# Rows leave the projection unscaled; their roots are made by VectorE once per routing batch

### What does this kernel compute?

```python
x = layernorm(x + attn(x))                        # attn ends in: x_gated @ out_proj_w.T + out_proj_b
# ffn(x):
h = (x - mu) / sqrt(var + 1e-5) * ln_gamma + ln_beta
shared_out = silu(h @ sw1.T) @ sw2.T
probs = softmax(h @ router_w.T)
top_prob, top_idx = max(probs), argmax(probs)
routed_out = (expert top_idx of h) * top_prob
x = layernorm(x + shared_out + routed_out)
```

### Which lines change?

PE, ACT, DVE and POOL change their order and their share of the work:

- ACT copies rows and logits of a whole block unscaled out of the banks, one instruction each (`leave_bank`); only the rows' copy stands before DVE's statistics, which now read the copied rows.
- DVE makes the roots once per routing batch by a bit shift and three Newton steps (`batch_root`, 16 operations), scales the batch's logits, and writes the factor into a new, 132nd element of each row.
- POOL makes no roots any more: its two power operations are gone and it only sorts and scatters.
- In the sorted stage ACT scales each loaded page in place by that element, eight pages ahead (`scale_page`); the transpose waits for it.
- At the passage, the first `down` goes before the last block's release, the last batch's count is moved from position 1 to 4, its exponentials from 1 to 5, and its routing steps pause for positions 0.75 to 2 and then go two to a slot.

```diff
-ROW = DM + 3
+ROW = DM + 4
...
 def project(k):
...
-        pe.wait_ge(S["c_z"], TB * (k - 1))
+        pe.wait_ge(S["c_z"], k - 1)
         pe.wait_ge(S["c_lg"], k - 1)
...
 def turn(g):
...
-        pe.wait_ge(S[f"d_in{j % ZS}"], 16 * (j // ZS + 1))
+        pe.wait_ge(S["d_z"], j + 1)
...
 for j in range(NPOS + 2):
     if j == 2:
-        pe.wait_ge(S["c_z"], NT)
+        down(0)
+        pe.wait_ge(S["c_z"], NBLK)
         pe.wait_ge(S["c_lg"], NBLK)
...
-    if j == 1:
+    if j >= 3:
+        down(j - 2)
+    if j == 4:
         count(NB - 1)
-    if j >= 2:
-        down(j - 2)
...
-def normalise(k):
-    act.wait_ge(S["c_lg"], k + 1)
+def leave_bank(k):
+    act.wait_ge(S["c_out"], k + 1)
...
-    for j in range(TB):
-        t = TB * k + j
-        af(z_rows[:, t, 0:DM], out_tile(k, j), ACT.Copy, scale=kk[:, t:t + 1]).then_inc(S["c_z"], 1)
+    cols = slice(TB * k, TB * (k + 1))
+    at = 1024 + 1024 * (k % 2)
+    raw = banks[:, at:at + 1024].rearrange("p (n x) -> p n x", n=2)[:, :, 0:2 * XW]\
+        .rearrange("p n (j w) -> p n j w", j=2)
+    af(z_rows[:, cols, 0:DM].rearrange("p (n j) w -> p n j w", n=2), raw[:, :, :, 0:DM], ACT.Copy)\
+        .then_inc(S["c_z"], 1)
+    af(logits[:, :, cols].rearrange("p e (n j) -> p n j e", n=2), raw[:, :, :, DM:XW], ACT.Copy)\
+        .then_inc(S["c_lg"], 1)
...
+def scale_page(j):
+    act.wait_ge(S[f"d_in{j % ZS}"], 16 * (j // ZS + 1))
+    af(zs[j % ZN][:, 0:DM], zs[j % ZN][:, 0:DM], ACT.Copy, scale=zs[j % ZN][:, DM + 3:DM + 4]).then_inc(S["d_z"], 1)
...
+    if k == NBLK - 2:
+        for j in range(LOAD):
+            scale_page(j)
...
+leave_bank(NBLK - 1)
+for j in range(LOAD, 2 * LOAD):
+    scale_page(j)
...
-    if j == 1:
+    if j == 5:
         exponentials(NB - 1)
...
+    if j + 2 * LOAD < NPOS:
+        scale_page(j + 2 * LOAD)
...
+def batch_root(b, s):
+    t0, t1 = R_TILE[b], R_TILE[b + 1]
+    n = t1 - t0
+    lg = logits[:, :, t0:t1]
+    x, h, y, t = (ap[:, 0:2 * n] for ap in (rt_x, rt_h, rt_y, rt_t))
+    dve.wait_ge(S["r_dve"], n_r[0])
+    if s == 0:
+        dve.wait_ge(S["c_ag"], t1)
+        r(v.tensor_scalar(x[:, 0:n], mv[:, t0:t1, 1], 1.0 + EPS, EPS * EPS, ALU.mult, ALU.add))
+        r(v.tensor_scalar(x[:, n:2 * n], mv[:, t0:t1, 1], EPS, None, ALU.add))
+    elif s == 1:
+        r(v.tensor_scalar(h.bitcast(I32), x.bitcast(I32), 1, None, ALU.arith_shift_right))
+    elif s == 2:
+        r(v.tensor_scalar(y.bitcast(I32), h.bitcast(I32), -1.0, float(0x5f3759df), ALU.mult, ALU.add))
+    elif s < 12 and s % 3 == 0:
+        r(v.tensor_tensor(h, x, y, ALU.mult))
+    elif s < 12 and s % 3 == 1:
+        r(v.scalar_tensor_tensor(out=t, in0=h, scalar=-0.5, in1=y, op0=ALU.mult, op1=ALU.mult))
+    elif s < 12:
+        r(v.scalar_tensor_tensor(out=y, in0=t, scalar=1.5, in1=y, op0=ALU.add, op1=ALU.mult))
+    elif s == 12:
+        dve.wait_ge(S["c_lg"], R_BLK[b + 1])
+        r(v.tensor_tensor(lg, lg, over_e(y[:, 0:n], n), ALU.mult))
+        r(v.tensor_tensor(t[:, 0:n], x[:, 0:n], y[:, 0:n], ALU.mult))
+        r(v.tensor_copy(z_rows[:, t0:t1, DM + 3], y[:, 0:n]))
...
 def moments(k):
-    dve.wait_ge(S["c_out"], k + 1)
+    dve.wait_ge(S["c_z"], k + 1)
     for j in range(TB):
-        v.bn_stats(stats[k % 2][:, j, :], out_pair(k, j // 2)[:, j % 2, 0:DM]).then_inc(S["c_st"], 1)
-        beside(k, 1 + j)
+        v.bn_stats(stats[k % 2][:, j, :], z_rows[:, TB * k + j, 0:DM]).then_inc(S["c_st"], 1)
+        beside(k, 3 + j)
...
-    v.tensor_scalar(var_a[k % 2][:, :], mv[:, TB * k:TB * (k + 1), 1], 1.0 + EPS, EPS * EPS, ALU.mult,
-                    ALU.add).then_inc(S["c_u"], 1)
...
-def shift_and_logits(k):
-    dve.wait_ge(S["c_k"], k + 1)
...
 for k in range(NBLK):
     if k + 1 < NBLK:
         gate_mul(k + 1)
     beside(k, 0)
+    for h in range(NH):
+        if k + 3 < NBLK:
+            gather(k + 3, h)
+        beside(k, 1 + h)
...
     moments(k)
-    if k + 3 < NBLK:
-        gather(k + 3, 0)
-    beside(k, 10)
-    if k + 3 < NBLK:
-        gather(k + 3, 1)
-    beside(k, 11)
-    shift_and_logits(k)
...
-for stage in range(6):
-    route(NB - 1, stage)
+for stage in range(ROOT_STAGES):
+    batch_root(NB - 1, stage)
 def in_between(j, m):
-    stage = 6 + 4 * j + m
-    if stage <= 27:
+    slot_at = 4 * j + m
+    if slot_at < 3:
+        stages = range(2 * slot_at, 2 * slot_at + 2)
+    elif slot_at >= 8:
+        stages = range(2 * slot_at - 10, min(2 * slot_at - 8, 28))
+    else:
+        stages = ()
+    for stage in stages:
         route(NB - 1, stage)
...
-for k in range(NBLK):
-    root(k)
-    if k == WC:
-        row_numbers()
-    for b in range(NB - 1):
-        if k == R_BLK[b + 1]:
-            widths(b)
-    if 7 <= k < 12:
-        sort_rows(0, 4 * (k - 7), 4 * (k - 6))
-    elif 12 <= k < NBLK - 1:
-        sort_rows(1, 3 * (k - 12), 3 * (k - 11))
+row_numbers()
+for b in range(NB):
+    sort_rows(b, 0, TB * ROUTE[b])
...
-sort_rows(1, 9, 20)
-widths(2)
-sort_rows(2, 0, 24)
```

More of the change, by code:

```diff
@@ L138, in build @@
         mv = sb("mv", [P, NT, 2])
-        var_a = [sb(f"var_a{r}", [P, TB]) for r in range(2)]
-        kk = sb("kk", [P, NT])
         mv_d = [late[:, 1504 + 16 * r:1520 + 16 * r].rearrange("p (m s) -> p m s", s=2) for r in range(NRING)]
@@ L143, in build @@
         stats_d = late[:, 1320:1344].rearrange("p (m s) -> p m s", m=LOAD)
-        half_neg = sb("half_neg", [P, TB])
-        half_pos = sb("half_pos", [P, MAXT])
         w_taps = late[:, 512:1024]
@@ L212, in part @@
             return scratch[:, 1024 + at:1024 + at + width]
-        mx, best, posf, total, ratio = (part(24 * m, 24) for m in range(5))
+        mx, best, posf, total = (part(24 * m, 24) for m in range(4))
+        rt_x, rt_h, rt_y, rt_t = (part(768 + 48 * m, 48) for m in range(4))
         v2 = part(128, 16).bitcast(I32)
@@ L244, in build @@
             "cT_in0", "cT_in1", "c_x2", "c_gate", "c_ytr", "c_mul", "c_xb", "c_out",
-            "c_st", "c_ag", "c_u", "c_k", "c_lg", "c_z",
-            "r_dve", "r_exp", "r_pe", "r_cst", "r_sinv", "fill_in", "unused", *(f"scat{b}" for b in range(NB)),
+            "c_st", "c_ag", "c_lg", "c_z",
+            "r_dve", "r_exp", "r_pe", "r_cst", "fill_in", "unused", *(f"scat{b}" for b in range(NB)),
             "w_in1", "w_in2", "w_q", "w_sub", "w_s", "w_t", "w_c",
-            *(f"d_in{r}" for r in range(ZS)), "d_t", "d_h", "d_w", "d_up", "d_act", "d_o", "d_f1", "d_f", "d_st", "d_ag", "d_rt", "d_nb", "d_y",
+            *(f"d_in{r}" for r in range(ZS)), "d_z", "d_t", "d_h", "d_w", "d_up", "d_act", "d_o", "d_f1", "d_f", "d_st", "d_ag", "d_rt", "d_nb", "d_y",
             *(f"d_sc{m}" for m in range(YR)))}
@@ L349, in _ @@
             pe.wait_ge(S["params_in"], 16 * NPAR)
-            pe.wait_ge(S["consts"], 8)
+            pe.wait_ge(S["consts"], 7)
             def turn_taps():
@@ L561, in _ @@
             pe.wait_ge(S["w_c"], 9)
-            pe.wait_ge(S["c_z"], NT - TB)
+            pe.wait_ge(S["c_z"], NBLK - 1)
             pe.wait_ge(S["c_lg"], NBLK - 1)
@@ L632, in _ @@
             keep_taps()
-            act.wait_ge(S["consts"], 8)
+            act.wait_ge(S["consts"], 7)
             for k in range(NBLK):
@@ L679, in add_out_bias @@
                 af(xb[k % 3], xT_sb[k % 2], ACT.Identity, bias=outb).then_inc(S["c_xb"], 1)
-            def out_tile(k, j):
-                at = 1024 + 1024 * (k % 2) + 512 * (j // 2) + XW * (j % 2)
-                return banks[:, at:at + DM]
-            def normalise(k):
-                act.wait_ge(S["c_lg"], k + 1)
+            def leave_bank(k):
+                act.wait_ge(S["c_out"], k + 1)
                 if k == 7:
                     act.wait_ge(S["w_sub"], 2 * WC)
-                for j in range(TB):
-                    t = TB * k + j
-                    af(z_rows[:, t, 0:DM], out_tile(k, j), ACT.Copy, scale=kk[:, t:t + 1]).then_inc(S["c_z"], 1)
+                cols = slice(TB * k, TB * (k + 1))
[6 more added lines that the diff above has]
+                    .then_inc(S["c_lg"], 1)
             def exponentials(b):
@@ L730, in _ @@
                 if k >= 1:
-                    normalise(k - 1)
+                    leave_bank(k - 1)
+                if k == NBLK - 2:
+                    for j in range(LOAD):
+                        scale_page(j)
                 if k + 2 < NBLK:
@@ L738, in _ @@
                     scale_rows(k)
-            normalise(NBLK - 1)
+            leave_bank(NBLK - 1)
+            for j in range(LOAD, 2 * LOAD):
+                scale_page(j)
             def hidden(j):
@@ L788, in _ @@
             table(v.tensor_tensor(wk, db, cpar, ALU.mult))
-            dve.wait_ge(S["consts"], 8)
+            dve.wait_ge(S["consts"], 7)
             def wide(ap):
@@ L949, in gate_mul @@
                 v.tensor_tensor(rows, rows, gates, ALU.mult).then_inc(S["c_mul"], 1)
-            def out_pair(k, n):
-                at = 1024 + 1024 * (k % 2) + 512 * n
```

(50 more changed lines are left out.)

### Where does the old version spend its time?

How to read it: one execution, slowest core, us unless ns; L and a number is a source line. 1 busy time by engine, 2 the same in 40 slices (tenths; PEclk the granted TensorE clock), 3 DMA queues, 4 the chain that set the end, 5 groups by cost and what they waited for, 6 DMA issues and landing times.

```text
span 406.9 us, 8333 instructions
## 1 busy us (share of the span) xinstructions
PE 355.6 (87%) x2672; PEld 267.0 (66%) x2672; DVE 302.3 (74%) x1044; ACT 236.7 (58%) x465; POOL 203.5 (50%) x228
## 2 busy tenths in 40 slices
PE   3799999979999989998985976899999999999900
PEld 1344444434444467785764866799999999999900
DVE  7878976647788798889585844877877777888850
ACT  5699565445555569787555526345566565567520
POOL 5723232322100002153888887777777744546771
PEclk9999999989999999999988888999999999999975
DMA  5106582076430021111221241234233222221110
GB/s 154 52 26 106 123 158 55 0 240 219 178 142 3 0 80 53 53 52 58 68 68 52 56 107 55 67 81 104 68 99 97 89 67 73 74 60 41 52 52 19
DMA packets 46971, 32.58 MB, mean 80 GB/s; under 512 B 26721, under 2 KB 39777, under 8 KB 46929
## 3 DMA queue, kind: packets, MB, share of 16 engines
q1 hardware_dynamic: 41168, 18.01, 18.8%
q0 software_dynamic: 5184, 13.78, 9.4%
q10 hardware_dynamic: 576, 0.27, 0.3%
HBM read 16.16 MB, written 13.77 MB: 74 GB/s over the span
## 4 chain that ended last, share of the span: by engine, by line
PE 70%; POOL 13%; DVE 8%; issue 4%; ACT 1%; DMA 1%; SPq 0%; POOLq 0%; DVEq 0%; ACTq 0%
PE bank L380 11%; PE bank L543 8%; PE bank L554 7%; PE bank L557 7%; PE bank L540 7%; POOL sorted_rows L1363 7%; PE bank L401 6%; PE bank L419 5%; PE bank L386 4%; PE bank L462 4%; PE bank L430 4%; PE bank L482 3%; POOL kk L1342 2%; PE bank L480 2%; PE bank L513 2%
## 5 line engine op out<-in xcount | busy, mean ns | idle before, releaser
L1380 POOL DMA_INDIRECT out<-u_reg,e_reg x71 | 69.0, 972 | 36.3 <-ACT u_reg L753 23.8
L745 ACT ACTIVATE u_reg<-bank 128x512 f32<-128x512 f32 x71 | 42.4, 598 | 60.2 <-PE bank L543 57.2
L1363 POOL DMA_INDIRECT sorted_rows<-t_reg,slot x64 | 66.4, 1037 | 19.4 <-issue 17.8
L380 PE MATMUL bank<-work,late 128*128 128x512 f32 (+3 forms) x112 | 50.1, 590 | 0.0
L1342 POOL TENSOR_TENSOR kk<-var_a,half_neg 128x4 f32<-128x4 f32 x16 | 16.5, 1031 | 64.6 <-DVE var_a L1120 64.4
L543 PE MATMUL bank<-u_reg 128*128 128x128 f32 x284 | 45.6, 284 | 2.1 <-DVE u_reg L1154 2.1
L540 PE MATMUL bank<-u_reg 128*128 128x128 f32 x284 | 44.3, 279 | 2.0 <-ACT t_reg L691 2.0
L1307 POOL TENSOR_TENSOR work<-work 128x512 f32<-128x512 f32 x18 | 23.0, 1276 | 45.0 <-DVE work L821 44.9
L554 PE MATMUL bank<-u_reg 128*128 128x128 f32 x284 | 43.4, 275 | 0.0
L557 PE MATMUL bank<-u_reg 128*128 128x128 f32 x284 | 43.3, 275 | 0.0
L482 PE MATMUL bank<-w_ext,work 128*128 128x136 f32 x256 | 42.8, 293 | 0.0
(11 more groups left out here) (207 smaller groups left out, 723.1 us busy)
## 6 DMA issues: line engine op xcount, KB each, us to landing
work<-xT SPq DMA_DIRECT2D x32, 256.0 KB, 2.7
sorted_rows<-o_reg POOLq DMA_DIRECT2D x6, 786.0 KB, 4.1
e_reg<-sorted_rows SPq DMA_DIRECT2D x71, 65.5 KB, 2.2
out<-u_reg,e_reg POOLq DMA_INDIRECT x71, 2.2
t_reg<-t_reg SPq DMA_DIRECT2D x8, 128.0 KB, 3.1
work<-ew SPq DMA_DIRECT2D x8, 128.0 KB, 3.0
t_reg<-ew SPq DMA_DIRECT2D x1, 1024.0 KB, 8.0
sorted_rows<-t_reg,slot POOLq DMA_INDIRECT x64, 2.4
```

What stands on the lines that cost most here:

```text
L380: mm(tap_columns(at, tap), w_taps[:, tap * P:(tap + 1) * P], seen_columns(xT_sb[k % XR], tap), start=(tap == 3), stop=False)
L745: af(hs[j % 4], bank[2 + j % 3][:, :], ACT.Silu).then_inc(S["d_act"], 1)
L1363: g.indirect_dma_start(sorted_rows, bass.IndirectOffsetOnAxis(ap=slot[:, t:t + 1], axis=0), z_rows[:, t, :], None).then_inc(S[f"scat{b}"], 16)
L1380: g.indirect_dma_start(out, bass.IndirectOffsetOnAxis(ap=zs[j % ZN][:, DM:DM + 1].bitcast(I32), axis=0), yt[j % YR], None).then_inc(S[f"d_ ...
```

### What were the times without the change?

| | before |
|---|---|
| median of 3 runs | 406.37 us (405.18 to 410.02) |
| the profiled execution's own time | 409.91 us |
| its span in the profile | 406.9 us |
| PE busy | 355.6 us (87%) |
| DVE busy | 302.3 us (74%) |
| ACT busy | 236.7 us (58%) |
| POOL busy | 203.5 us (50%) |
| mean granted PE clock | 0.955 of full speed |

### What was predicted before the run?

The prediction took later blocks to be bound by a ring through VectorE, GpSimd and ScalarE to a free bank, not TensorE's work. 406.4 us less 13 saved plus 1 lost in the sorted stage gave about 394 us, range 386 to 402.

### Did it help?

Change in run time: +2.5%.

| | before | after |
|---|---|---|
| median | 406.52 us (405.18 to 410.02, 4 runs) | 419.02 us (416.84 to 420.86, 4 runs) |
| ratio to before | | 1.0251, 95% interval 1.0203 to 1.0299 |
| span of the profiled execution | 406.9 us | 418.8 us |
| mean granted PE clock | 0.955 | 0.941 |
| POOL busy | 203.5 us | 173.6 us |

A forecast was written before the change was run, and what follows sets the result against it.

The forecast's parts named there:

- the ring of variance, root, logits and copies: Later blocks: VectorE's variance, GpSimd's root, VectorE's logits and ScalarE's copies precede a free bank; said to bind the kernel.
- A bank waits only for ScalarE: Later blocks: with GpSimd out of the chain, only ScalarE would hold up a bank's release; 13 us counted as saved.
- the 13 us that the forecast counted as saved: Later blocks: part of 16.4 us of TensorE idling plus some 8 us of lowered clock, expected back.
- the stretch from 190 to 265 us: Four windows of later blocks, TensorE idle 16.4 of 75 us, clock 0.83 to 0.97; source of the expected gain.
- 12 forecast: Whole kernel: 13 us saved in the blocks against 1 us lost in the sorted stage, from 406.4 to about 394 us.
- The price in the sorted stage: Sorted stage: one more ScalarE scaling per page, 0.37 us, making about 1.5 of 1.88 us; 1 us lost.
- The way to a slower time that I named: Sorted stage: ScalarE delays hidden activations 0.3 us a page, 21 us over 71 pages, about 415 us; slower had chance 0.07.
- the price of what they replaced: VectorE in the blocks: new roots claimed to cost about what its logits and variance steps did.

### Why was the prediction wrong?

The forecast was 394 us and faster; the kernel took 419.02 us, 2.5% more than before. The forecast's main step was that a bank would wait for ScalarE alone once GpSimd had left the ring of variance, root, logits and copies, and that some 13 us of TensorE's idle time and lowered clock would come back.

- **The cause.** VectorE's statistics now read the rows that ScalarE copies, and ScalarE's program has that copy one turn late: behind the wait for a later block's gate inputs, behind scalings of weight rows and an input's bias. In the block traced, the copy started 5.3 us after the projection had ended. VectorE waited 26.2 us for such copies, and its gate products and routing steps stood behind, so that TensorE waited for them. With the copy moved into its own turn, and nothing else, the kernel took 398.22 us, 0.9756 of before, and that wait was 3.1 us. With the copy left late and the statistics read from the bank again, it took 398.14 us. So either edit takes back the whole loss and more.
- **The step that failed.** "A bank waits only for ScalarE", the step behind the 13 us that the forecast counted as saved, was true of the bank: TensorE never waited for the copy. But VectorE came to wait for it too, which the diff says in one line (the statistics wait for `c_z`, no longer for `c_out`), and the forecast never asked where in ScalarE's program that copy stood. In the trace of before, from 176 to 266 us, TensorE already waited more for VectorE (10.5 us: gate product, first choices of a batch, copied expert weights) than for banks that ScalarE had to leave (5.4 us), so whatever came to stand ahead of VectorE's work had to be priced (total us, times, longest):

```profile
PE bank L480 <- DVE work L949: 5.2, 2, 4.6
...
PE bank L480 <- ACT t_reg L691: 3.4, 3, 1.9
PE bank L490 <- DVE o_reg L996: 3.2, 1, 3.2
...
PE bank L543 <- DVE u_reg L1154: 2.1, 3, 1.0
PE bank L540 <- ACT t_reg L691: 2.0, 1, 2.0
```

- **Where it was lost.** The forecast took its gain from the stretch from 190 to 265 us, where TensorE had been idle, and no price from the blocks ahead of it. The first blocks, which had run at clock 1.00 with PE busy 30.47 of 31 us, lost most: in the traced execution 141 matmuls from 145 to 176 us instead of 190. The last gate-input matmul before the passage started 9.8 us later than before (237.53 against 227.77 us), of 11.9 us by which the span grew; the rest came behind it.
- **What was right.** There was time to win. The change with the copy in its own turn, at 0.9756 of before, is 10 us faster (408.25 to 398.22), against 12 forecast; the last gate-input matmul then starts 13.0 us earlier than before (214.76 us), and from 190 to 265 us TensorE is idle for 10.0 us where it had been idle for 16.4. Only the place of one call hid it. That GpSimd's root was what held the time is argued from the waits for it, which are gone; no run puts back the root alone.
- **The price in the sorted stage** was counted at 1 us and was no more: TensorE waited 1.0 us in all for scaled pages, for the first of them, and was busy 20.00 of 20 us in the middle of the stage both before and after, with ScalarE at 15.04 us. The way to a slower time that I named, ScalarE delaying the hidden activations, didn't happen; the slower time came from the blocks.
- **The roots.** I had them at about the price of what they replaced. Behind the late copy, leaving out their three Newton steps gave 9.8 us (419.02 to 409.22 us); with the copy in its own turn it gave 2.8 us (398.22 to 395.40 us). The likely reason is that VectorE was late already there and the steps stand before the count that TensorE waits for; no run shows that apart.

What stays open is how the 2 us lost behind the blocks divide. The old order of the passage, with the new roots, took 417.37 us, which is not told apart from 419.02 by their intervals. One wait there is a new one that the late copy does not explain: for the copied expert weights TensorE waited 2.1 us before, 7.8 us after, and still 7.2 us with the copy in its own turn.

### What carries over to other kernels?

When a reader moves from a bank to a copy of it, look up where in the copying engine's program the copy stands, and what that engine waits for ahead of it: a late copy that only a bank waited for becomes the start of another engine's work. Check a change to a ring also in the stretches that ran without a gap: they have nothing to win, and here the new wait cost most there. And do not price small operations by their length alone: 27 of about 0.2 us were worth 9.8 us in one order of the program and some 3 us in another.

### What was not expected of the hardware?

A short wait of TensorE can cost almost twice its length. In the changed kernel, after 2.08 us of idling the granted clock was 0.62 over the next 4.52 us, in which the 24 matmuls of a projection ran that take 2.78 us at 1.00. It is not so each time: in the run with the old order of the passage, whose blocks are the same, TensorE idled 2.48 us up to 155.38 us, and the clock stayed at 1.00 over the next 4.50 us, while in the changed kernel the same wait of 2.48 us, up to 157.69 us, was followed by 4.49 us at 0.63 (window start:end, length, busy us with instructions of PE, PEld, DVE, ACT and POOL, PE clock, DMA share, GB/s; the first line from the run with the old order, the second from the changed kernel):

```profile
155.38:159.88 4.50, 4.50 (x28) 3.62 (x29) 3.89 (x13) 1.77 (x5) 0.00 (x0) 1.00 0.00 0
...
157.69:162.18 4.49, 4.49 (x24) 4.49 (x25) 3.32 (x11) 1.77 (x5) 0.00 (x0) 0.63 0.00 0
```

So the same wait weighs differently from one execution to the next, and these runs do not show what decides it. With the copy in its own turn the clock stayed at 1.00 from 145 to 230 us; as changed it was 0.89, 1.00, 0.83 and 0.91 in the four windows of that stretch. TensorE's 13 waits on VectorE, from 140 to 290 us, were 22.6 us in all (7.8, 6.3, 5.8 and 2.7), none longer than 3.5 us; the lowered clock comes on top of them.
